# Typed-attention layer of a graph network: the update product with features on the partitions, a copy and four transposes

## The chip, the cores and the metric

The kernel runs on one core of one Trainium2 chip. A core has a matrix engine (TensorE, PE in the profile), a vector engine (VectorE, DVE), a scalar engine (ScalarE, ACT), GpSimd (POOL) and a queue for transfers (SyncE, SP). Each engine works through a queue of its own in order, and they wait for each other by semaphores. The metric is the device time of one execution in microseconds (us).

## The reference

Four layers of a graph network run one after the other over 50,000 nodes and 25,000 edges, sorted by target node, 128 features each. Each starts with a layer norm and a ReLU and adds its result to `x`. The change touches the third, typed attention:

```python
q = _typed_proj(x, Wq, bq, node_type); kk = _typed_proj(x, Wk, bk, node_type); vv = _typed_proj(x, Wv, bv, node_type)
# per edge: keys and values of the source through the matrix of the edge's type, query of the target
att = jnp.sum(qe * k_rel, axis=-1) * pri_e / SQRT_DK
att_exp = jnp.exp(att - seg_max[edge_dst]); denom = segment_sum(att_exp, edge_dst)
aggr = segment_sum(alpha[:, :, None] * msg, edge_dst)
h_new = _typed_proj(jax.nn.gelu(aggr, approximate=False), W_upd, b_upd, node_type)
out = h_new + x            # then a layer norm, and gamma and beta of the node's type
```

`_typed_proj` multiplies each row by the weight matrix of its node's type (three types) and adds that type's bias. The last one, with `W_upd`, is the update product.

## The kernel before, in words

Edges are worked on in groups of 512 (G), four tiles of 128 (T = 4); there are 50 groups in a layer of edges. Every engine has one list of steps for each layer, and `pipeline` runs through that list once for each group. Each step carries a lag: a step with lag 3 works on the group three behind the one with lag 0. The order in the lists is the order in the queues; nothing else sets it. Buffers are handed on by counting semaphores: `wait_ge` waits for a value, `freed` waits until a reader is done.

In the typed-attention layer, for each group, TensorE's list is: key product (lag 1), value product (1), spread of the attention weights (2), query product (1), turning of the reciprocal sums (2), the two relation products (1), gamma and beta of the type (2), attention sums (1), update product (2), and the transposes of the normalised source and target rows (0). A typed product is made by three masked copies of its input, one for each type, which VectorE writes (`masks`, L835), and three products added up in one PSUM bank, plus a product with a one-hot matrix for the bias (`typed`, L1410 and L1412).

The update product (`l2_update`, L1486 to L1494) is the exception: there the masked activations `gm` are the stationary operand and the weights `Wu` move, 128 columns at a time. So for each of the four tiles it issues three products (L1492) and the bias (L1493), and its result in bank 6 has edges on the partitions, as its reader needs it. The reader is `l2_sum` on VectorE (lag 3, L933), which adds the rows held back and takes their statistics.

VectorE's list is: masks of the source (1), one-hots of the types (1), masks of the target (1), residual sum (3), masks of the keys (1), denominator (2), masks of the values (1), reciprocal (2), shift of the last norm (3), aggregation (2), statistics of the rows gathered (0), next gather's indices, division (2), output rows (3), product of query and key (1), masks for the update (2), shift (0), maximum (1), gates (0). The key product waits for the first of them. ScalarE's list begins with the exponential (2) and ends with the copy of gamma and beta out of PSUM (2). GpSimd gathers and scatters rows.

Of the kernel before, what the change touches and what calls it, by code (L numbers as in the profile page):

```python
# [10 lines left out]
P = 128  # L11
D = 128
T = 4
G = P * T
H = 8
DK = D // H
K = 3
# [75 lines left out]
def gnn(nc, NP, EP, edge_ends, x, eidx, keys, skeys, etypes, ntype, w, scratch, out):  # L93
# [9 lines left out]
    with ctx:  # L103
# [10 lines left out]
        ident = sb("ident", [P, P])  # L114
# [32 lines left out]
        agg = sb("agg", [P, 2, G])  # L147
# [56 lines left out]
        ein = view([H, 2, G]); eo = view([H, 2, G]); den = view([H, 2, G]); rr = view([P, T, H]); rb = view([P, T, H, DK])  # L204
        aS = view([P, G]); vA = view([P, G]); nrm = view([P, G]); gT = view([P, G]); gm = view([P, K, G])
        o2 = view([P, T, D]); y2 = view([P, T, D])
        held = view([P, 2, T, D])
# [24 lines left out]
        def stage(prefix, groups, names, transfers, buffers=2):  # L232
# [8 lines left out]
            for n, total in transfers.items():  # L241
                if prefix + n not in pairs:
# [15 lines left out]
                        "gidx gate rst var sd ln vard sdd lnd h hd keep s d ms md oh k v q qc km vm kr m prod att "  # L258
                        "ein eo a ac c den dent rden rb r va agg nrm g gm u ubg ubgc hold var3 sd3 ln3 y row",
                        {"src": four, "dst": four, "scat": 2 * four, "keys": 16 * HALF, "types": 48 * HALF})  # L260
# [17 lines left out]
        def at(i, b):  # L278
            return i * 2 + b
# [201 lines left out]
        def _(dve):  # L481
# [316 lines left out]
            S2 = L["l2"]  # L798
# [24 lines left out]
            def l2_one_hots(i, b):  # L823

                g = at(i, b)
                dve.wait_ge(*S2["types"][b].count(48 * (i + 1)))
                freed(dve, S2["u"], g - 1)
                nc.vector.tensor_scalar(ohT[:, b].rearrange("p k e -> p (k e)"),
                                        tyb[0:K * K, b].rearrange("p k e -> p (k e)"), kind[:, 0:1], None, ALU.is_equal)\
                  .then_inc(S2["oh"].sem, 1)  # L830
# [92 lines left out]
            def l2_mask_upd(i, b):  # L923
                dve.wait_ge(*S2["g"].count(at(i, b) + 1))
                freed(dve, S2["u"], at(i, b))
                masks(tyb[:, b, 1, :], gT[:], gm, S2["gm"])
# [113 lines left out]
        def _(act):  # L1040
# [165 lines left out]
            def l2_hold(i, b):  # L1206
# [5 lines left out]
                nc.scalar.activation(held[:, 1], keep[:, b], ACT.Copy).then_inc(S2["hold"].sem, 1)  # L1212

            def l2_gain(i, b):
                freed(act, S2["row"], at(i, b))
                copy(S2, "ubg", at(i, b), gain[:], bank[:, 3:5, :].rearrange("p k (t d) -> p k t d", t=T), "ubgc")
            pipeline(act, HALF, [(None, lag, work) for lag, work in (
                (2, l2_exp), (3, l2_std3), (2, l2_weights), (2, l2_spread_rden), (3, l2_norm3), (1, l2_query),
                (0, l2_std), (2, l2_gelu), (2, l2_hold), (0, l2_norm), (0, keep_rows("l2", "hold")), (2, l2_gain))])
# [32 lines left out]
        def _(pe):  # L1252
# [232 lines left out]

            def l2_update(i, b):  # L1486
                g = at(i, b)
                pe.wait_ge(*S2["gm"].count(g + 1))
                for t in range(T):
                    c = slice(t * P, (t + 1) * P)  # L1490
                    for k in range(K):
                        nc.tensor.matmul(bank[:, 6, c], gm[:, k, c], Wu[:, k, :], start=(k == 0), stop=False)  # L1492
                    last = nc.tensor.matmul(bank[:, 6, c], ohT[:, b, 1, c], tparts[:, 3, :], start=False, stop=True)  # L1493
                last.then_inc(S2["u"].sem, 1)  # L1494
            pipeline(pe, HALF, [(None, lag, work) for lag, work in (
                (1, l2_key), (1, l2_value), (2, l2_spread), (1, l2_query), (2, l2_rden), (1, l2_relate), (2, l2_affine),
                (1, l2_att), (2, l2_update), (0, l2_turn))])
# [87 lines left out]
```

## Time and profile before

| | us |
|---|---|
| median of three runs | 4948.15 |
| lowest and highest | 4941.44, 4951.68 |
| profiled execution, from its first to its last instruction | 4947.5 |
| mean granted clock of TensorE over the span | 0.843 of full |
| busy over the span: TensorE, VectorE, GpSimd, ScalarE | 3743.5, 3767.0, 3311.4, 2384.2 |

The profile is of one execution. A row of a timeline says when a piece of work starts (us from the start of the span), how long it lasts, its engine, the line in the kernel, the operation, what it writes and reads and how often it was merged; in brackets stands the idle time of the engine before it and what ended it. All the layers' working buffers are views into one tensor, `arena`, so that name says little; the line does. A float product of TensorE shows as two instructions for each one in the code.

### The profile page before, as it was taken

How to read it: one execution, taken by the hardware profiler on the slowest of the kernel's cores; microseconds unless marked ns; L12 is line 12 of the kernel's file. 1: busy time of each engine (PE TensorE's matmuls, PEld its weight loads, DVE VectorE, ACT ScalarE, POOL GpSimd, SP SyncE). 2: the span in 40 equal slices, each digit the busy share in tenths (PEclk: the TensorE clock that was granted, in tenths of full speed). 3: DMA queues.
4: the chain of work that ended last, by engine and by line, in shares of the span. 5: the costliest groups of instructions: out<-in, count | busy, mean ns of one | idle time of the engine just before them, and what ended most of it. 6: DMA issues, size and time to landing. Idle time of an engine off the chain costs nothing. (4 is left out here: it accounts for less than half of the span.)

```text
span 4947.5 us, 79951 instructions
## 1 busy us (share of the span) xinstructions
PE 3743.5 (76%) x14561; PEld 1987.6 (40%) x14561; DVE 3767.0 (76%) x13713; ACT 2384.2 (48%) x5150; POOL 3311.4 (67%) x3225
## 2 busy tenths in 40 slices
PE   2357777688888878888886999999999994566664
PEld 0012222355555534444443444444444442333333
DVE  6778888666666578888885999999999994665554
ACT  0001111355555456666663555555555554555554
POOL 5767777677777766666665456566565646777776
PEclk9998888798999978888887999999999996666656
DMA  0014444455555544444554122222222221222221
GB/s 21 0 43 113 111 112 112 118 159 157 157 160 161 144 126 139 145 142 144 147 149 99 54 67 64 64 75 68 70 73 68 77 58 35 47 48 47 48 48 34
DMA packets 682550, 458.37 MB, mean 93 GB/s; under 512 B 163970, under 2 KB 603784, under 8 KB 682474
## 3 DMA queue, kind: packets, MB, share of 16 engines
q1 hardware_dynamic: 316074, 174.97, 13.8%
q0 software_dynamic: 102400, 151.49, 11.2%
q10 hardware_dynamic: 264000, 131.10, 8.8%
q14 instruction: 54, 0.44, 0.0%
q8 instruction: 22, 0.36, 0.0%
HBM read 279.77 MB, written 197.02 MB: 96 GB/s over the span
## 5 line engine op out<-in xcount | busy, mean ns | idle before, releaser
L444 POOL DMA_INDIRECT mem_x<-row,sidx x600 | 630.2, 1050 | 561.6 <-DVE row L670 348.9
L438 POOL DMA_INDIRECT xs<-mem_x,gidx x600 | 626.4, 1044 | 322.2 <-issue 190.1
L438 POOL DMA_INDIRECT xd<-mem_x,gidx x600 | 611.4, 1019 | 183.0 <-issue 176.0
L412 POOL DMA_INDIRECT arena<-in_ntype,arena x400 | 405.9, 1015 | 171.4 <-issue 92.2
L444 POOL DMA_INDIRECT out_x<-row,sidx x400 | 407.9, 1020 | 139.7 <-issue 121.0
L1053 ACT ACTIVATE arena<-bank 128x512 f32<-128x512 f32 (+1 forms) x300 | 199.5, 665 | 509.4 <-PE bank L1518 193.3
L1048 ACT ACTIVATE arena<-arena 128x128 f32<-128x128 f32 x800 | 329.4, 482 | 182.5 <-DVE arena L498 180.1
L1048 ACT ACTIVATE hs<-xs,nb,rs 128x128 f32<-128x128 f32 x800 | 328.6, 481 | 152.6 <-DVE nb L498 145.8
L1361 PE MATMUL bank<-arena,ident 128*128 128x512 f32 x400 | 271.4, 766 | 166.0 <-ACT arena L1048 165.7
L835 DVE SCALAR_TENSOR_TENSOR arena<-arena,bank 128x512 f32<-128x512 f32 (+1 forms) x600 | 371.9, 670 | 15.7 <-PE bank L1412 8.6
L1255 PE MATMUL bank<-ident,hs 128*128 128x128 f32 x800 | 166.3, 343 | 233.0 <-ACT hs L1048 232.6
L429 POOL DMA_INDIRECT mem_rec<-arena x200 | 215.6, 1078 | 116.7 <-DVE arena L622 59.9
L1311 PE MATMUL bank<-arena 128*128 128x400 f32 x400 | 216.2, 626 | 85.0 <-DVE arena L609 63.1
L1043 ACT ACTIVATE sd<-mv,epsc 128x4 f32<-128x4 f32 x400 | 111.3, 296 | 343.2 <-DVE mv L491 342.6
L438 POOL DMA_INDIRECT xs<-in_x,gidx x200 | 209.6, 1048 | 71.1 <-issue 62.1
L1048 ACT ACTIVATE hd<-xd,nb,rs 128x128 f32<-128x128 f32 x600 | 244.8, 478 | 0.0
L438 POOL DMA_INDIRECT xd<-in_x,gidx x200 | 200.1, 1000 | 61.0 <-issue 61.0
L487 DVE BATCH_NORM_STATS2 stats<-xd 128x6 f32<-128x128 f32 x600 | 130.9, 281 | 132.2 <-DMA xd<-mem_x,gidx 122.0
L1410 PE MATMUL bank<-arena,Wq 128*128 128x512 f32 x300 | 229.2, 926 | 0.0
L1281 PE MATMUL bank<-arena 128*128 128x400 bf16 x200 | 102.9, 514 | 162.1 <-DVE arena L561 162.0
L1410 PE MATMUL bank<-arena,Wk 128*128 128x512 f32 x300 | 152.5, 647 | 92.8 <-DVE arena L835 92.8
L487 DVE BATCH_NORM_STATS2 stats<-xs 128x6 f32<-128x128 f32 x800 | 171.0, 274 | 60.9 <-DMA xs<-in_x,gidx 36.0
(228 smaller groups left out, 9876.9 us busy)
## 6 DMA issues: line engine op xcount, KB each, us to landing
mem_x<-arena ACTq DMA_DIRECT2D x300, 256.0 KB
arena<-in_x SPq DMA_DIRECT2D x200, 256.0 KB
kb<-in_keys SPq DMA_DIRECT2D x150, 256.5 KB
mem_x2n<-arena ACTq DMA_DIRECT2D x100, 256.0 KB
arena<-mem_x2n SPq DMA_DIRECT2D x100, 256.0 KB
out_x<-arena ACTq DMA_DIRECT2D x100, 256.0 KB
arena<-mem_edge_kinds SPq DMA_DIRECT2D x100, 256.0 KB, 3.5
arena<-in_skeys SPq DMA_DIRECT2D x200, 64.0 KB, 2.9
```

Source lines behind the costliest of these rows:

```text
L412: pool.indirect_dma_start(out=tyi[:, m, k:k + 1], out_offset=None, in_=ntype, in_offset=bass.IndirectOffsetOnAxis(ap=recs[:, m, k:k + 1], ...
L429: pool.indirect_dma_start(out=rec, out_offset=bass.IndirectOffsetOnAxis(ap=posi[:, m:m + 1], axis=0), in_=recs[:, m, :], in_offset=None).t ...
L438: pool.indirect_dma_start(out=dst[:, t, :], out_offset=None, in_=table, in_offset=bass.IndirectOffsetOnAxis(ap=index[:, t:t + 1], axis=0), ...
L444: pool.indirect_dma_start(out=table, out_offset=bass.IndirectOffsetOnAxis(ap=sidx[:, b, t:t + 1], axis=0), in_=row[:, b, t, :], in_offset= ...
L487: last = nc.vector.bn_stats(out=st[:, t, :], in_=src[:, t, :])
L835: last = nc.vector.scalar_tensor_tensor(out=dst_[:, k, :], in0=types_, scalar=float(k), in1=src, op0=ALU.is_equal, op1=ALU.mult)
L1048: last = nc.scalar.activation(dst[:, t, :], src[:, t, :], func, bias=n_[:, t:t + 1], scale=r_[:, t:t + 1])
L1053: nc.scalar.activation(dst, src, func, **kw).then_inc(S[ready].sem, 1)
L1255: last = nc.tensor.transpose(dst[:, t * P:(t + 1) * P], src[:, t, :], ident[:])
L1311: nc.tensor.matmul(bank[:, 6 + m % 2, 0:NHI], OLT[:, m % 2, :], table[:], start=True, stop=True)\
L1361: return nc.tensor.matmul(bank[:, n, :], ident[:], src.rearrange("p t d -> p (t d)"), start=True, stop=False)
L1410: nc.tensor.matmul(bank[:, n, :], W[:, k, :], cols[:, k, :], start=(k == 0), stop=False)
```

## The change

The update product changes sides. `Wu` becomes the stationary operand and all 512 columns of a masked copy move at once, so three products and one for the bias do for the group, and the result has features on the partitions. It signals `uf`. ScalarE copies it into a new buffer `uF` (`l2_updated`, first in its list, lag 3) and signals `ufc`. TensorE turns it back with four transposes into the same PSUM bank (`l2_rows`, second in its list, lag 3), and those signal `u`, for which the residual sum waits as before. VectorE's waits for the buffers `ohT` and `gm` go to `uf`.

```diff
@@ -256,7 +257,7 @@
-                        "ein eo a ac c den dent rden rb r va agg nrm g gm u ubg ubgc hold var3 sd3 ln3 y row",
+                        "ein eo a ac c den dent rden rb r va agg nrm g gm uf ufc u ubg ubgc hold var3 sd3 ln3 y row",
@@ -824,7 +825,7 @@
-                freed(dve, S2["u"], g - 1)
+                freed(dve, S2["uf"], g - 1)
@@ -922,7 +923,7 @@
-                freed(dve, S2["u"], at(i, b))
+                freed(dve, S2["uf"], at(i, b))
@@ -1211,11 +1212,15 @@
+            def l2_updated(i, b):
+                freed(act, S2["u"], at(i, b))
+                copy(S2, "uf", at(i, b), uF[:], bank[:, 6, :], "ufc")
...
-                (2, l2_exp), (3, l2_std3), (2, l2_weights), (2, l2_spread_rden), (3, l2_norm3), (1, l2_query),
+                (3, l2_updated), (2, l2_exp), (3, l2_std3), (2, l2_weights), (2, l2_spread_rden), (3, l2_norm3), (1, l2_query),
@@ -1484,16 +1489,21 @@
             def l2_update(i, b):
                 g = at(i, b)
                 pe.wait_ge(*S2["gm"].count(g + 1))
+                for k in range(K):
+                    nc.tensor.matmul(bank[:, 6, :], Wu[:, k, :], gm[:, k, :], start=(k == 0), stop=False)
+                nc.tensor.matmul(bank[:, 6, :], tparts[:, 3, :], ohT[:, b, 1, :], start=False, stop=True)\
+                  .then_inc(S2["uf"].sem, 1)
+
+            def l2_rows(i, b):
+                pe.wait_ge(*S2["ufc"].count(at(i, b) + 1))
                 for t in range(T):
-                    c = slice(t * P, (t + 1) * P)
-                    for k in range(K):
-                        nc.tensor.matmul(bank[:, 6, c], gm[:, k, c], Wu[:, k, :], start=(k == 0), stop=False)
-                    last = nc.tensor.matmul(bank[:, 6, c], ohT[:, b, 1, c], tparts[:, 3, :], start=False, stop=True)
+                    last = nc.tensor.transpose(bank[:, 6, t * P:(t + 1) * P], uF[:, t * P:(t + 1) * P], ident[:])
                 last.then_inc(S2["u"].sem, 1)
             pipeline(pe, HALF, [(None, lag, work) for lag, work in (
-                (1, l2_key), (1, l2_value), (2, l2_spread), (1, l2_query), (2, l2_rden), (1, l2_relate), (2, l2_affine),
+                (1, l2_key), (3, l2_rows), (1, l2_value), (2, l2_spread), (1, l2_query), (2, l2_rden), (1, l2_relate), (2, l2_affine),
                 (1, l2_att), (2, l2_update), (0, l2_turn))])
```

TensorE's queue before, from the attention sums (L1454) of one group over the update (L1492, L1493) and the transposes of the next group's rows (L1255) to the key (Wk) and value (Wv) products; the names in brackets are the semaphores waited for:

```order
L1454 MATMUL bank<-arena,head 8x512 [waits edge_nrm,edge_prod]
L1492 MATMUL bank<-Wu,arena 128x128 [waits edge_gm]
L1492 MATMUL bank<-Wu,arena 128x128 x2
L1493 MATMUL bank<-tparts,arena 128x128
...
L1255 MATMUL bank<-ident,hs 128x128 [waits edge_ac,edge_h]
...
L1255 MATMUL bank<-ident,hd 128x128 [waits edge_agg,edge_hd]
...
L1410 MATMUL bank<-arena,Wk 128x512 [waits edge_prod,edge_ms]
L1410 MATMUL bank<-arena,Wk 128x512 x2
L1412 MATMUL bank<-arena,tparts 128x512 [waits edge_oh]
L1410 MATMUL bank<-arena,Wv 128x512 [waits edge_ubgc]
```

The same place after the change:

```order
L1459 MATMUL bank<-arena,head 8x512 [waits edge_nrm,edge_prod]
L1496 MATMUL bank<-arena,Wu 128x512 [waits edge_gm]
L1496 MATMUL bank<-arena,Wu 128x512 x2
L1497 MATMUL bank<-arena,tparts 128x512
L1260 MATMUL bank<-ident,hs 128x128 [waits edge_ac,edge_h]
...
L1260 MATMUL bank<-ident,hd 128x128 [waits edge_agg,edge_hd]
...
L1415 MATMUL bank<-arena,Wk 128x512 [waits edge_prod,edge_ms]
L1415 MATMUL bank<-arena,Wk 128x512 x2
L1417 MATMUL bank<-arena,tparts 128x512 [waits edge_oh]
L1503 MATMUL bank<-ident,arena 128x128 [waits edge_ufc]
L1503 MATMUL bank<-ident,arena 128x128 x3
L1415 MATMUL bank<-arena,Wv 128x512 [waits edge_ubgc]
```

Four rounds of three products and a bias have become one, and four transposes (L1503) that wait for ScalarE's copy stand between the key and the value product, behind the key product's wait for the source masks (`edge_ms`). `u` is signalled there and no longer at the end of the update.

ScalarE's queue before, from the copy of the target rows (L1079) to the table load for the last norm; the copy of 128x1024 is that of gamma and beta:

```order
L1079 ACTIVATE keep<-xd 128x512 [waits edge_hold,edge_dst_1]
L1053 ACTIVATE arena<-bank 128x1024 [waits edge_ubg,edge_row]
L1053 ACT_TABLE_LOAD [waits edge_ein,edge_den]
L1053 ACTIVATE arena<-arena 8x1024 [waits edge_c]
L1043 ACT_TABLE_LOAD
```

And after the change:

```order
L1080 ACTIVATE keep<-xd 128x512 [waits edge_hold,edge_dst_1]
L1054 ACTIVATE arena<-bank 128x1024 [waits edge_ubg,edge_row]
L1054 ACTIVATE arena<-bank 128x512 [waits edge_uf,edge_u]
L1054 ACT_TABLE_LOAD [waits edge_ein,edge_den]
L1054 ACTIVATE arena<-arena 8x1024 [waits edge_c]
L1044 ACT_TABLE_LOAD
```

The copy of the update product (128x512, waiting for `uf`) has come between that of gamma and beta and the exponential.

## Rows read from the trace of the kernel before

**Rows 1.** The page: span, and VectorE's busy tenths in 40 equal slices.
```profile
span 4947.5 us, 79951 instructions
...
DVE  6778888666666578888885999999999994665554
```

**Rows 2.** Busy time by stretch: us; PE, PEld, DVE, ACT, POOL busy; PEclk, DMA share, GB/s.
```profile
2715.10:4040.50 1325.40, 1237.37 (x4466) 617.93 (x4466) 1235.58 (x3133) 723.12 (x1264) 783.71 (x740) 0.92 0.23 68
```

**Rows 3.** Timeline of PE, key products of eight groups: start, us, engine, line, operation [idle before].
```profile
2715.06 4.81 PE L1410 MATMUL bank<-arena,Wk 128*128 128x512 f32 x6 [5.04 <-DVE arena L835]
2744.52 2.84 PE L1410 MATMUL bank<-arena,Wk 128*128 128x512 f32 x6 [1.59 <-DVE arena L835]
...
2939.70 4.32 PE L1410 MATMUL bank<-arena,Wk 128*128 128x512 f32 x6 [2.07 <-DVE arena L835]
...
2996.81 2.84 PE L1410 MATMUL bank<-arena,Wk 128*128 128x512 f32 x6 [2.02 <-DVE arena L835]
...
3307.14 2.84 PE L1410 MATMUL bank<-arena,Wk 128*128 128x512 f32 x6 [1.77 <-DVE arena L835]
3335.07 2.84 PE L1410 MATMUL bank<-arena,Wk 128*128 128x512 f32 x6 [2.03 <-DVE arena L835]
...
3503.51 4.53 PE L1410 MATMUL bank<-arena,Wk 128*128 128x512 f32 x6 [2.11 <-DVE arena L835]
...
4068.04 2.84 PE L1410 MATMUL bank<-arena,Wk 128*128 128x512 f32 x6 [1.59 <-DVE arena L835]
```

**Rows 4.** Timeline of DVE, group of the key product at 3307.14.
```profile
3305.22 1.86 DVE L835 SCALAR_TENSOR_TENSOR arena<-arena,bank 128x512 f32<-128x512 f32 x3
...
3307.68 1.86 DVE L835 SCALAR_TENSOR_TENSOR arena<-arena,bank 128x512 f32<-128x512 f32 x3
3309.47 0.67 DVE L933 TENSOR_TENSOR arena<-arena,bank 128x512 f32<-128x512 f32 x1
...
3311.49 1.85 DVE L835 SCALAR_TENSOR_TENSOR arena<-arena,bank 128x512 f32<-128x512 int32 x3
...
3325.84 1.88 DVE L835 SCALAR_TENSOR_TENSOR arena<-arena 128x512 f32<-128x512 f32 x3
```

**Rows 5.** Timeline of PE, the same group, from the update ahead of it.
```profile
3300.18 0.94 PE L1492 MATMUL bank<-Wu,arena 128*128 128x128 f32 x6
...
3304.27 0.66 PE L1255 MATMUL bank<-ident,hs 128*128 128x128 f32 x4
3304.77 0.60 PE L1255 MATMUL bank<-ident,hd 128*128 128x128 f32 x4
...
3309.91 0.38 PE L1412 MATMUL bank<-arena,tparts 9*128 9x512 bf16 x1
3310.23 2.84 PE L1410 MATMUL bank<-arena,Wv 128*128 128x512 f32 x6
...
3313.23 1.02 PE L1461 MATMUL bank<-arena,headT 8*128 8x512 f32 x2
...
3315.83 4.54 PE L1410 MATMUL bank<-arena,Wq 128*128 128x512 f32 x6
...
3320.62 0.66 PE L1475 MATMUL bank<-ident,arena 128*128 128x128 f32 x4
3321.11 2.74 PE L1416 MATMUL bank<-arena,Ra 128*128 128x512 f32 x6
```

**Rows 6.** Timeline of ACT, the same group.
```profile
3304.12 1.00 ACT L1053 ACTIVATE arena<-bank 128x1024 f32<-128x1024 f32 x1
...
3306.43 1.06 ACT L1053 ACTIVATE arena<-arena 8x1024 f32<-8x1024 f32 x1
...
3314.34 0.60 ACT L1053 ACTIVATE arena<-bank 128x512 f32<-128x512 f32 x1 [2.43 <-PE bank L1461]
```

**Rows 7.** Timeline of DVE, key masks of the group whose key product starts at 3052.56.
```profile
3057.45 1.88 DVE L835 SCALAR_TENSOR_TENSOR arena<-arena,bank 128x512 f32<-128x512 int32 x3 [0.45 <-PE bank L1412]
```

**Rows 8.** Waits from 2600 to 4150: engine, line, waited for: us, times, longest.
```profile
DVE arena L933 <- PE bank L1493: 6.4, 2, 5.8
```

More of the change, by code:

```diff
@@ L205, in gnn @@
         aS = view([P, G]); vA = view([P, G]); nrm = view([P, G]); gT = view([P, G]); gm = view([P, K, G])
+        uF = view([P, G])
         o2 = view([P, T, D]); y2 = view([P, T, D])
```

## The prediction

> **What bounds the kernel now.** I read the page first: the span is 4947.5 us, and the row of DVE shows its fullest stretch from the 22nd to the 33rd of the 40 slices [rows 1]. That is the typed-attention stage, the only one that the change touches. The busy time over that stretch (48 groups of edges less a little) comes next: in 1325.4 us TensorE is busy 1237.37, VectorE 1235.58, ScalarE 723.12 and GpSimd 783.71 [rows 2]. Two engines stand at 93%, so shares don't say which of them sets the pace; the order within a group must.
>
> For that I took the timeline of TensorE, filtered on the first product of each group (the key product, Wk). It has 50 such rows, of which eight stand here. From the start at 2744.52 to that at 4068.04 are 47 groups [rows 3]: 1323.52 / 47 = 28.16 us a group. Before each of these products TensorE sat idle for a mask from VectorE, 1.59 to 2.11 us. Twelve of the 47 groups take 29.0 to 29.3 us, the other 35 some 27.8 (28.16 x 47 - 12 x 29.2, over 35). The group from 3307.14 to 3335.07 is one of the latter (27.93).
>
> In the timeline of VectorE for that group no piece has more than 0.2 us of idle time before it: mask of the source rows at 3305.22, one-hots, mask of the target rows at 3307.68, residual sum (L933) at 3309.47, masks of the keys at 3311.49, masks for the update at 3325.84 [rows 4]. So VectorE sets the pace: whatever delays it by a microsecond in each group costs a microsecond a group, unless it is made good by a wait that it had anyway.
>
> TensorE runs without a gap from the key product to the transposes of the next group (3333.04, which is 2.03 us ahead of 3335.07), and then waits for VectorE [rows 3, 5]. Where the twelve long groups come from: in four of them the key product took 4.32 to 4.53 us instead of 2.84 [rows 3], TensorE being at half clock; in the other eight the half clock on the query product lasted longer. In the group looked at here, the query product takes 4.54 us at half clock where Wv, of the same size, takes 3.00 with its bias and up to the next instruction [rows 5]. VectorE's wait in a long group with a slow key product is short, 0.45 us before the masks of the keys [rows 7], as those masks normally have over 1 us in hand: key product ready at about 3310.3, masks at 3311.49 [rows 4, 5].
>
> **The change part by part.**
>
> The update product itself. Now it takes from 3300.18 to the next instruction at 3304.27, 4.09 us [rows 5]. The new form is Wv's: three float products with 512 columns moving and a one-hot product. Wv takes from 3310.23 to 3313.23, 3.00 us [rows 5]. TensorE saves 1.09 us a group.
>
> The four transposes. The same four, of rb, take from 3320.62 to 3321.11, 0.49 us, and their last result is there 0.66 us after the start [rows 5]. Net on TensorE: -1.09 + 0.49 = -0.60 us a group. Since TensorE already waits for VectorE in each group, this is worth nothing by itself; at the most it shortens the twelve long groups (1.4 us each).
>
> The ScalarE copy. A copy of 128x512 out of PSUM takes 0.60 us [rows 6]. ScalarE is half idle [rows 2]. It now stands behind the gain copy (3304.12 to 3305.12) and ahead of the exponential, whose table load and work move by 0.60 us, so that they end at about 3308.1 instead of 3307.49 [rows 6]; their reader on TensorE comes behind Wv at 3313.23 [rows 5], so 5 us cover it. The copy itself ends at about 3305.7, which is 4.5 us before TensorE needs it. If that cover were gone, each microsecond over it would be paid in full.
>
> Where the transposes stand. This is the part that costs. They are queued behind the key product of the following group, and the residual sum on VectorE waits for them. The old update was over when the next instruction began at 3304.27, 5 us before the sum started at 3309.47. In the new order the key product can start only once VectorE's source mask is done (3307.14), and its bias starts at 3309.91; the next instruction follows 0.32 us behind such a bias (3309.91 to 3310.23), which puts the transposes at 3310.23, their result at 3310.23 + 0.66 = 3310.89, and VectorE goes on at about 3310.94, with 0.05 for the signal [rows 3, 5] (the 0.05 is an estimate). Between the source mask and the sum VectorE has only the one-hots and the target mask, 2.4 us of work, so it stands still for 3310.94 - 3309.47 = 1.47 us [rows 4]. Behind the sum on VectorE wait the key masks, the maximum, and in the end the next source mask, on which the next key product hangs: nothing gives the time back. Bounds: not under 1.25 (if the result takes only the 0.49 us that the transposes occupy and the signal nothing), and over 1.47 whenever the key product is slow.
>
> A group at full clock on the key path is then 27.8 + 1.47 = 29.27 us. The delays of the twelve long groups, with TensorE 0.60 + 1.47 us earlier relative to VectorE, vanish.
>
> The clock on the key path. TensorE's idle time before the key product grows. The update masks end at 3325.84 + 1.88 + 1.47 = 3329.19; the update runs to 3332.2, the transposes of the next group take 1.1 (3304.27 to 3305.37) to 3333.3; the next key product starts at 3335.07 + 1.47 = 3336.54. Idle: 3.24 us instead of 2.03 [rows 3 to 5]. In the trace of before, of the 34 steady key products with under 1.9 us idle ahead none was slow; of the 14 with 2.02 to 2.11 four were slow, 1.48 to 1.69 us longer; the one with 5.04 was slow too (4.81 us) [rows 3]. A slow key product was half hidden; now all of it stands on VectorE's path. With 3.24 us idle I take three groups in four as slow (an estimate between 4 in 14 and all), at 1.3 us each, a little under 1.48 as part of a half-clock stretch can fall into the idle time: 0.98 us a group. Ends: nothing, and 1.6 in every group.
>
> The Trainium skill, TensorE: Matmul & The Clock Gate, in the section on how the oscillation bites in real kernels, says that an engine that waits between bursts of products is put back to half rate, and pays for it again in each burst. The rows above agree for the wait of 5.04 us and in part for those of 2.1 us. By that rule every group would be slow (the second rival below).
>
> Sum: 29.27 + 0.98 - 28.16 = +2.09 us a group. The first two groups wait for data and are left out: 48 x 2.09 = +100 us. Against the profiled execution of 4947.5 us (0.65 us under the median of 4948.15) this gives 5048 us. The other stages don't change.
>
> **The rivals.**
>
> *The stall alone*, the clock staying as good as it was: 48 x (29.27 - 28.16) = +53 us, 5001 us. For it: ten of the 14 key products with some 2 us idle ahead ran at full clock. Against it: 3.24 us is more than any of these had. Chance 0.25.
>
> *Every key product at half clock* at 1.6 us: 48 x (29.27 + 1.6 - 28.16) = +130 us, 5078 us. For it: the wait of 5.04 us. It is also what the page named above would have. Chance 0.15.
>
> *TensorE is the bound and VectorE follows*: then the 0.60 us saved in a group counts, -29 us, 4919 us. For it: TensorE's busy share is as high, and the source mask starts only 0.3 us behind the transposes that it reads (3304.93 and 3305.22). Against it: VectorE's row has no wait, TensorE's has one in each group [rows 3, 4]. It decides if the sum doesn't start later behind the key product than the present 2.33 us (3307.14 to 3309.47), that is if the four transposes come ahead of the key product or the sum has other work ahead of it; the order of the queues speaks against both. Chance 0.04.
>
> The forecast (stall, and half clock in most groups) has the remaining 0.56, with a range of its own of 5018 to 5066 us.
>
> **How the numbers follow.** What this kernel's runs can tell from no change is 0.2%, 10 us. All cases but the last are slower by far more: slower 0.95, within 0.2% 0.02 (gains of the long groups against a stall that is mostly hidden), faster 0.03. The range of 8 in 10 takes the stall alone in with its lower bound nearly (a stall of 1.25 us gives 4991) and reaches up to the case of all slow keys: 4992 to 5083 us.
>
> **What would show it.** In the profile of the changed kernel: VectorE's residual sum with a wait of about 1.5 us (3 where the key is slow) for the transposes in each group, some 70 to 150 us in all, where there were 6.4 us in two groups [rows 8]; the interval between key products at 29.3 us or, with a slow key, 30.4 to 31; idle time of about 3.2 us before each key product; key products of 4 us and over in most groups; four transposes and an update of 3.0 us; ScalarE's copy without anyone waiting for it. I am wrong if the sum finds its rows ready (then the time is near or under that of before), or if the key products stay at 2.84 us (5001 us).

## The result and the profile after

| | before | after |
|---|---|---|
| median, us | 4946.57 (4 runs, 4941.44 to 4951.68) | 5079.27 (4 runs, 5077.30 to 5087.38) |
| ratio, 95% interval | | 1.0272 (1.0257 to 1.0287) |
| profiled execution, us | 4947.5 | 5085.2 |

The change makes the kernel 2.7% slower, 133 us. The page of the changed kernel, its span and the slices of TensorE, VectorE and TensorE's clock, against [rows 1]:

```profile
span 5085.2 us, 78390 instructions
...
PE   2357777688888788888886888888888885556655
...
DVE  6778888666666588888876888888888885665664
...
PEclk9998888798999788788877888888888886766665
```

The stretch of nines in VectorE's row, which runs from the 23rd slice to the 33rd, has become one of eights. Busy time and clock from the second key product to the last, 48 groups (us; PE, PEld, DVE, ACT, POOL busy; PEclk), against [rows 2], whose stretch has 47:

```profile
2724.30:4203.20 1478.90, 1311.00 (x3741) 575.64 (x3741) 1264.87 (x3199) 761.86 (x1339) 793.30 (x748) 0.88 0.22 62
```

VectorE is busy for 86% of it where it was for 93%, and the granted clock of TensorE fell from 0.92 to 0.88. The key products (timeline of TensorE) are the measure of a group's length, as in [rows 3]:

```profile
2753.19 2.84 PE L1415 MATMUL bank<-arena,Wk 128*128 128x512 f32 x6 [2.28 <-DVE arena L836]
...
3343.00 2.84 PE L1415 MATMUL bank<-arena,Wk 128*128 128x512 f32 x6 [1.71 <-DVE arena L836]
...
3373.29 4.34 PE L1415 MATMUL bank<-arena,Wk 128*128 128x512 f32 x6 [2.37 <-DVE arena L836]
...
4203.17 2.84 PE L1415 MATMUL bank<-arena,Wk 128*128 128x512 f32 x6 [2.29 <-DVE arena L836]
```

From 2753.19 to 4203.17 are 47 groups, 1449.98 / 47 = 30.85 us each, against 28.16. Over 48 groups that is 129 us, which is the loss but for the few us by which runs differ. From the 13th group on two kinds take turns: one of 30.30 us with a key product at full clock and one of 31.14 us with a slow one. In all, 25 of 47 key products are slow.

In VectorE's timeline the residual sum (L934) now has a wait in both kinds, where [rows 4] had none, and the maximum (L877) has one in the groups with a fast key product:

```profile
3343.44 1.86 DVE L836 SCALAR_TENSOR_TENSOR arena<-arena,bank 128x512 f32<-128x512 f32 x3
3346.95 0.69 DVE L934 TENSOR_TENSOR arena<-arena,bank 128x512 f32<-128x512 f32 x1 [1.65 <-PE bank L1503]
...
3350.76 1.27 DVE L891 TENSOR_TENSOR_SCAN arena<-arena 8x512 f32<-8x512 f32 x1
...
3366.84 0.14 DVE L877 COPY arena<-arena 8x1 f32<-8x1 f32 x1 [0.63 <-PE bank L1459]
...
3378.57 0.69 DVE L934 TENSOR_TENSOR arena<-arena,bank 128x512 f32<-128x512 f32 x1 [2.88 <-PE bank L1503]
```

The sum waits for the transposes (L1503). With a fast key product it waits 1.65 us, with a slow one 2.88. TensorE's timeline of the same group shows what comes behind, against [rows 5]:

```profile
3345.77 0.38 PE L1417 MATMUL bank<-arena,tparts 9*128 9x512 bf16 x1
3346.08 0.66 PE L1503 MATMUL bank<-ident,arena 128*128 128x128 f32 x4
3346.57 2.74 PE L1415 MATMUL bank<-arena,Wv 128*128 128x512 f32 x6
...
3352.17 1.59 PE L1473 MATMUL bank<-ident,arena 8*128 8x8 f32 x8 [0.82 <-DVE arena L891]
3353.69 5.49 PE L1415 MATMUL bank<-arena,Wq 128*128 128x512 f32 x6
...
3366.73 2.85 PE L1496 MATMUL bank<-arena,Wu 128*128 128x512 f32 x6
3369.51 0.39 PE L1497 MATMUL bank<-arena,tparts 9*128 9x512 bf16 x1
3369.83 0.66 PE L1260 MATMUL bank<-ident,hs 128*128 128x128 f32 x4
```

The transposes start 0.31 us behind the start of the key bias and hold TensorE for 0.49 us. The update with its bias takes 3.10 us (3366.73 to 3369.83). One wait is new: the small turns of the denominator (L1473) wait 0.82 us for VectorE's denominator scan (L891), which stands behind the residual sum and is late with it. Behind that idle time the query product runs wholly at half clock, 5.49 us, the attention sums come late, and VectorE waits 0.63 us for them at L877. The waits in sum, from 2600 to 4700 us (engine, line, what ended it: us, times, longest; so in all the experiments):

```profile
DVE arena L934 <- PE bank L1503: 122.0, 50, 6.6
...
PE bank L1473 <- DVE arena L891: 34.9, 48, 0.9
...
DVE arena L877 <- PE bank L1459: 20.7, 29, 2.3
...
DVE arena L836 <- PE bank L1260: 9.4, 19, 1.6
```

The sum waited for 6.4 us before [rows 8] and waits for 122.0 now. The last line belongs to the groups with a slow key product, from the 13th group on. In them the query product is at full clock and the update at half clock (4.48 us), so the transposes of the next group's rows are late, and VectorE waits 0.43 us for them ahead of its next source mask.

### The profile page after: what moved, and what is told of

It is laid out like the page before. It is cut to its first block and busy times, and to the rows that moved or that the text cites. A ratio compares the mean times of both kernels' runs of the same rounds, so it can differ in the third digit from the quotient of the medians.

```text
span 5085.2 us, 78390 instructions
## 1 busy us (share of the span) xinstructions
PE 3809.7 (75%) x13711; PEld 1938.3 (38%) x13711; DVE 3777.5 (74%) x13713; ACT 2408.3 (47%) x5200; POOL 3312.1 (65%) x3225
## 5 line engine op out<-in xcount | busy, mean ns | idle before, releaser
L439 POOL DMA_INDIRECT xs<-mem_x,gidx x600 | 608.0, 1013 | 330.5 <-issue 194.9
L439 POOL DMA_INDIRECT xd<-mem_x,gidx x600 | 623.1, 1038 | 182.8 <-issue 176.1
L1054 ACT ACTIVATE arena<-bank 128x512 f32<-128x512 f32 x350 | 223.7, 652 | 450.8 <-PE bank L1528 192.8
L1415 PE MATMUL bank<-arena,Wk 128*128 128x512 f32 x300 | 186.9, 772 | 108.9 <-DVE arena L836 108.9
L1054 ACT ACTIVATE arena<-arena 128x512 f32<-128x512 f32 (+1 forms) x200 | 147.4, 737 | 161.3 <-DVE arena L902 157.4
L1415 PE MATMUL bank<-arena,Wq 128*128 128x512 f32 x300 | 218.4, 886 | 0.0
```

The source lines that it names most:

```text
L439: pool.indirect_dma_start(out=dst[:, t, :], out_offset=None, in_=table, in_offset=bass.IndirectOffsetOnAxis(ap=index[:, t:t + 1], axis=0), ...
L1054: nc.scalar.activation(dst, src, func, **kw).then_inc(S[ready].sem, 1)
L1415: nc.tensor.matmul(bank[:, n, :], W[:, k, :], cols[:, k, :], start=(k == 0), stop=False)
```

## The experiments

Each is the changed kernel with one edit, unless it says otherwise. Ratios are to the kernel before, run beside it on the same chip.

**Is it the place of the transposes?** First, ahead of the key product:

```diff
-                (1, l2_key), (3, l2_rows), (1, l2_value), (2, l2_spread), ...
+                (3, l2_rows), (1, l2_key), (1, l2_value), (2, l2_spread), ...
```

> The changed kernel with one edit: the four transposes stand ahead of the key product in TensorE's queue, not behind it. Theory (VectorE stands still because the transposes are queued behind the key product): the sum finds its rows ready, its wait goes from 115 us to under 10, a group takes 27.6 to 28.1 us, the time is 4920 to 4950 us, at or a little under the kernel before. Rival (the new form, the copy or the transposes cost the time wherever they stand): 5040 us or more. Rival (the clock alone, by TensorE's longer idle time): half of the loss stays, some 5010 us.

Measured: 4951.91 us against 4954.03, ratio 0.9995 (0.9986 to 1.0005). TensorE's wait for the copy, in sum and in one group, and the key product behind it:

```profile
PE bank L1503 <- ACT arena L1054: 47.8, 44, 1.2
```

```profile
3134.02 0.66 PE L1503 MATMUL bank<-ident,arena 128*128 128x128 f32 x4 [1.17 <-ACT arena L1054]
3135.51 2.84 PE L1415 MATMUL bank<-arena,Wk 128*128 128x512 f32 x6 [0.83 <-DVE arena L836]
```

The residual sum waits in the last two groups only, as it did before. The transposes now wait about 1.1 us for ScalarE's copy, in time that TensorE has to spare anyway. With the copy, the transposes and the new form all in place, the whole loss is gone, so it came from the place of the transposes. But this edit does two things at once: it takes VectorE's standstill away, and it splits TensorE's idle time into two shorter stretches (1.17 and 0.83 us) with work between them. How much each was worth is for the experiments below. The range expected was 4920 to 4950 and the value lies 2 us above it; the group is as long as before, 28.18 us, with six slow key products of 47. TensorE's 0.60 us a group bought nothing.

Then the other way, behind the value product:

```diff
-                (1, l2_key), (3, l2_rows), (1, l2_value), (2, l2_spread), ...
+                (1, l2_key), (1, l2_value), (3, l2_rows), (2, l2_spread), ...
```

> The changed kernel with the four transposes behind the value product, one product later. Theory: the wait of the sum grows by the value product, 2.96 us at full clock, in each group, from 1.65 or 2.88 to 4.6 or more, 50 times: about +145 us on the changed kernel, 5225 us (5190 to 5260). Rival (the place doesn't matter): 5080 us, as the changed kernel.

Measured: 5307.47 us, ratio 1.0713 (1.0691 to 1.0734). The waits:

```profile
DVE arena L934 <- PE bank L1503: 325.0, 50, 7.7
...
PE bank L1473 <- DVE arena L891: 164.3, 48, 3.6
...
DVE arena L877 <- PE bank L1459: 36.0, 47, 2.3
```

The direction is the theory's, the size isn't: +228 us on the changed kernel where +145 was expected (some 218 by the two ratios, since the runs were on different chips). The group is 35.58 us long, 4.73 more than in the changed kernel. The value product accounts for 3 us of that; it ran at full clock. The sum's wait grew by 4.1 us a group, (325.0 - 122.0) / 50, and its further 1.1 us come from the key product: 43 of 47 were slow here (25 in the changed kernel), 21 of them wholly at half clock. The remaining 0.6 us or so is spread over later waits, of which the list shows that at L877 (36.0 us against 20.7).

**Can VectorE work in the gap?** The denominator scan moved ahead of the sum:

```diff
-                (1, l2_mask_src), (1, l2_one_hots), (1, l2_mask_dst), (3, l2_sum),
-                (1, l2_mask_k), (2, l2_den), ...
+                (1, l2_mask_src), (1, l2_one_hots), (1, l2_mask_dst), (2, l2_den), (3, l2_sum),
+                (1, l2_mask_k), ...
```

> The changed kernel with one edit on VectorE: the denominator scan (1.27 us, ready long before) moved from behind the key masks to ahead of the residual sum, into the time in which VectorE stands still. Theory: the wait of the sum falls by 1.2 us in each group (1.65 to about 0.4) and TensorE's wait for the denominator (0.65 to 0.82 us in each group) goes; 50 x 1.2 = 60 us and up to 50 x 0.5 = 25 us more: 4995 to 5025 us. Rival (the sum's wait is not what lengthens the group): no change, 5080 us.

Measured: 5026.92 us, ratio 1.0148 (1.0120 to 1.0176), 2 us above the range expected. The sum's wait fell to 74.0 us and TensorE's for the denominator is no longer in the list. The sum's wait is 0.2 us in groups with a fast key product, as expected, and 1.8 to 3.4 us in those with a slow one, which was not expected to count so much. TensorE's idle time before the key product is longer (2.64 us on average against 2.15), and 27 of 47 key products are slow:

```profile
3156.78 4.20 PE L1415 MATMUL bank<-arena,Wk 128*128 128x512 f32 x6 [2.66 <-DVE arena L836]
3186.62 5.48 PE L1415 MATMUL bank<-arena,Wk 128*128 128x512 f32 x6 [2.94 <-DVE arena L836]
```

**Is the new form at fault by itself?** Without the copy and the transposes; the residual sum reads the update product as it is, with features on the partitions. The kernel leaves the turning back out, so it doesn't compute the layer; it is of use for its time alone:

```diff
-                (3, l2_updated), (2, l2_exp), ...
+                (2, l2_exp), ...
-                (1, l2_key), (3, l2_rows), (1, l2_value), ...
+                (1, l2_key), (1, l2_value), ...
-                dve.wait_ge(*S2["u"].count(g + 1))
+                dve.wait_ge(*S2["uf"].count(g + 1))
```

> The changed kernel without ScalarE's copy and without the four transposes: the residual sum reads the update product as it is, features on the partitions, so this part of the computation is left out. It shows the new form of the product alone. Theory: TensorE has 1.09 us less in each group and VectorE waits for nothing new; VectorE's work is 27.5 to 27.8 us a group, so the time is 4915 to 4945 us, 0 to 30 us under the kernel before. Rival (fewer columns and loads make TensorE's clock worse by themselves): above 4960 us.

Measured: 5023.43 us, ratio 1.0131 (1.0110 to 1.0152). That is the great miss among the expectations: 1.09 us less for TensorE in each group, no new item to wait for, and 1.3% slower. The rival had it right as to the time. The key products of three groups in a row:

```profile
3153.54 5.49 PE L1415 MATMUL bank<-arena,Wk 128*128 128x512 f32 x6 [3.02 <-DVE arena L836]
3184.01 5.48 PE L1415 MATMUL bank<-arena,Wk 128*128 128x512 f32 x6 [2.80 <-DVE arena L836]
3214.51 4.23 PE L1415 MATMUL bank<-arena,Wk 128*128 128x512 f32 x6 [2.66 <-DVE arena L836]
```

TensorE is done sooner, sits idle for 2.7 us in place of 1.8, and then 43 of 47 key products are slow, 20 of them wholly at half clock (5.49 us instead of 2.84). VectorE waits for them at the key masks, and again behind them for the small turns of the denominator:

```profile
DVE arena L836 <- PE bank L1417: 45.6, 44, 2.7
...
DVE arena L900 <- PE bank L1473: 35.3, 45, 4.1
```

A group takes 29.85 us. The two waits together, 80.9 us, are about the 79 us (47 x 1.69) by which the groups are longer than before.

**The clock taken away.** The same kernel, with the turning back left out as above, and three products that nobody reads in front of the wait:

```diff
             def l2_key(i, b):
                 g = at(i, b)
-                pe.wait_ge(*S2["ms"].count(g + 1))
                 freed(pe, S2["prod"], g)
+                for _ in range(3):
+                    nc.tensor.matmul(bank[:, 2, 0:K * D], Wk[:, 0, :], Wq[:].rearrange("p k d -> p (k d)"), start=True, stop=True)
+                pe.wait_ge(*S2["ms"].count(g + 1))
```

> The new form of the product alone (the residual sum reads it as it is, without the copy and the transposes: that part of the computation is left out), plus three products of 384 columns that nobody reads, ahead of the key product's wait, where TensorE sat idle 2.7 us a group. They take about 1.9 us. Theory (the form alone was 69 us slower than the kernel before because TensorE's longer idle time brought 43 of 47 key products to half clock): key products at 2.84 us in nearly all groups, a group at 27.5 to 28.1 us in place of 29.85, the time 4925 to 4955 us though TensorE does more. Rival (the new form costs time of its own): no gain, 5023 us or more.

Measured: 4933.90 us, ratio 0.9962 (0.9946 to 0.9977). With 1.9 us more to do for TensorE in each group the kernel became 1.7% faster (1.0131 to 0.9962). Its key products in the same stretch:

```profile
3143.80 2.74 PE L1415 MATMUL bank<-arena,Wk 128*128 128x512 f32 x6
3171.41 2.84 PE L1415 MATMUL bank<-arena,Wk 128*128 128x512 f32 x6 [0.87 <-DVE arena L836]
```

None of 47 is slow, and a group takes 27.99 us. So the loss of the form alone was the clock's: the same form with more work in the idle time has none of it.

The same with two such products on the changed kernel itself:

```diff
             def l2_key(i, b):
                 g = at(i, b)
-                pe.wait_ge(*S2["ms"].count(g + 1))
                 freed(pe, S2["prod"], g)
+                for _ in range(2):
+                    nc.tensor.matmul(bank[:, 2, 0:K * D], Wk[:, 0, :], Wq[:].rearrange("p k d -> p (k d)"), start=True, stop=True)
+                pe.wait_ge(*S2["ms"].count(g + 1))
```

> The changed kernel plus two products of 384 columns that nobody reads, ahead of the key product's wait (about 1.3 us in 1.7 to 2.4 us of idle time). It separates the standstill of VectorE from the clock. Theory (both count): key products at full clock in most groups, the wait of the sum 1.65 us in each group and seldom 2.9 or more; a group at 29.3 to 30.3 us in place of 30.85; 5005 to 5055 us. Rival (all of it is the queue order, the clock has no part): 5080 us or more.

Measured: 5029.56 us, ratio 1.0157 (1.0140 to 1.0174), a group 29.92 us. No key product is slow, and the sum still waits:

```profile
DVE arena L934 <- PE bank L1505: 77.6, 50, 7.1
...
PE bank L1475 <- DVE arena L891: 35.0, 48, 0.9
DVE arena L877 <- PE bank L1461: 22.3, 30, 2.3
```

Two kinds of groups are left but for a few between. One, about 16 of 47, takes 29.3 to 29.6 us, near the 29.27 of the prediction. The other, 27 of 47, takes mostly 30.3 to 30.4: its query product lasts over 5 us and VectorE waits for the attention sums. Whether TensorE's wait for the denominator (35.0 us) is what makes the query product slow for longer was tried with both edits at once, the scan ahead and the two products:

```diff
-                (1, l2_mask_dst), (3, l2_sum), (1, l2_mask_k), (2, l2_den), ...
+                (1, l2_mask_dst), (2, l2_den), (3, l2_sum), (1, l2_mask_k), ...
-                pe.wait_ge(*S2["ms"].count(g + 1))
                 freed(pe, S2["prod"], g)
+                for _ in range(2):
+                    nc.tensor.matmul(bank[:, 2, 0:K * D], Wk[:, 0, :], Wq[:].rearrange("p k d -> p (k d)"), start=True, stop=True)
+                pe.wait_ge(*S2["ms"].count(g + 1))
```

> The changed kernel with both: the denominator scan ahead of the residual sum on VectorE, and two products of 384 columns that nobody reads ahead of the key product's wait. Theory (what is left of the loss is VectorE's standstill behind the key product and the clock, and TensorE's wait for the denominator is what makes the half clock on the query product long): the sum waits 0.2 to 0.4 us, key products at 2.84 us, TensorE's wait for the denominator gone and query products over 5 us in under 10 of 47 groups where the fillers alone left 27; a group at 28.1 to 28.6 us, 4945 to 4975 us. Rival (the long half clock on the query product has another cause, such as the fillers themselves): over 20 of 47 such groups, 4985 us or more.

Measured: 4966.34 us, ratio 1.0021 (1.0011 to 1.0031), a group 28.42 us. The sum waits for 17.0 us in all, eight of 47 query products last over 5 us:

```profile
DVE arena L934 <- PE bank L1505: 17.0, 43, 6.7
DVE arena L877 <- PE bank L1461: 11.7, 15, 2.3
```

With the slow key products, most of the sum's wait and TensorE's wait for the denominator undone together, 0.2% remains.

**A version that beats both.** Transposes first, and one product that nobody reads in each of the two idle stretches, 0.64 us each:

```diff
-                (1, l2_key), (3, l2_rows), (1, l2_value), ...
+                (3, l2_rows), (1, l2_key), (1, l2_value), ...
             def l2_rows(i, b):
+                used(pe, S2["prod"], at(i, b) + 2, NGE)
+                nc.tensor.matmul(bank[:, 2, 0:K * D], Wk[:, 0, :], Wq[:].rearrange("p k d -> p (k d)"), start=True, stop=True)
                 pe.wait_ge(*S2["ufc"].count(at(i, b) + 1))
             def l2_key(i, b):
                 g = at(i, b)
-                pe.wait_ge(*S2["ms"].count(g + 1))
                 freed(pe, S2["prod"], g)
+                nc.tensor.matmul(bank[:, 2, 0:K * D], Wk[:, 0, :], Wq[:].rearrange("p k d -> p (k d)"), start=True, stop=True)
+                pe.wait_ge(*S2["ms"].count(g + 1))
```

> The transposes ahead of the key product, and one product of 384 columns that nobody reads (0.64 us each) ahead of the wait for the copy and another ahead of the key product's wait. Theory: the six slow key products of 47 go, long groups of 29.3 us become 27.9, a group takes 27.8 to 27.95 us in place of 28.18: 4925 to 4945 us, 10 to 15 us under the kernel before. Rival (the clock falls by the products with 8 rows, whatever stands before the key product): no change against the order without them, ratio 0.9995.

Measured: 4937.21 us against 4950.86, ratio 0.9973 (0.9962 to 0.9984), 14 us faster than the kernel before. No key product is slow. Six groups of 28.8 to 29.1 us are left, whose query products last 5.49 us, and five of 28.3 to 28.5 with an update at half clock, so the mean group is 28.02 us, above the 27.8 to 27.95 expected. That is 0.14 us under the kernel before, some 7 us over the stage; where the other 7 of the 14 us come from, these runs don't show.

Does the kernel before gain as much from such products, so that the new form has no part in it?

```diff
-                pe.wait_ge(*S2["ms"].count(g + 1))
                 freed(pe, S2["prod"], g)
+                for _ in range(2):
+                    nc.tensor.matmul(bank[:, 2, 0:K * D], Wk[:, 0, :], Wq[:].rearrange("p k d -> p (k d)"), start=True, stop=True)
+                pe.wait_ge(*S2["ms"].count(g + 1))
```

> The kernel before with two products of 384 columns that nobody reads ahead of the key product's wait (1.3 us in 1.6 to 2.1 us of idle time). Theory: the four slow key products of 47 go, the eight groups with a long half clock on the query product stay: 4 x 1.3 us, ratio 0.998 to 1.000. Rival: the half clock moves to another product and nothing is gained, or the query product is slow for longer, ratio 1.000 to 1.005.

Measured: 4953.98 us, ratio 1.0005 (0.9995 to 1.0015); the rival was right. The key products are all fast, but the half clock turns up elsewhere. TensorE in the group of the key product at 3195.08:

```profile
3203.77 2.84 PE L1410 MATMUL bank<-arena,Wq 128*128 128x512 f32 x6
...
3213.91 1.02 PE L1456 MATMUL bank<-arena,head 128*8 128x512 f32 x2 [0.70 <-DVE arena L867]
3215.72 1.38 PE L1494 MATMUL bank<-Wu,arena 128*128 128x128 f32 x6 [0.78 <-DVE arena L835]
...
3217.24 1.65 PE L1494 MATMUL bank<-Wu,arena 128*128 128x128 f32 x6
...
3222.62 1.11 PE L1255 MATMUL bank<-ident,hs 128*128 128x128 f32 x4
```

The query product was at full clock, so TensorE was early, waited twice (0.70 and 0.78 us), and the old update ran at half clock: 6.90 us from 3215.72 to 3222.62 instead of 4.09. The transposes of the next group's rows came late with it, and VectorE waited for them; such waits in sum:

```profile
DVE arena L835 <- PE bank L1255: 20.0, 15, 3.2
```

This group took 31.5 us. Where the new form ran at half clock in the version with transposes first, it and its bias took 4.5 to 4.8 us, and those groups took 28.3 to 28.5 us, half a microsecond over the others. With the same number of products that nobody reads in both, the new form and its transposes are worth 4953.98 - 4937.21 = 17 us, of which the 47 groups show 16 (28.37 - 28.02 = 0.35 us each).

**One miss more.** Two further products of that kind among those with eight rows, ahead of the query product:

```diff
                 nc.tensor.matmul(bank[:, 0, :], headT[:], eo[:, 0, :], start=True, stop=True).then_inc(S2["a"].sem, 1)
+                nc.tensor.matmul(bank[:, 4, 0:K * D], Wk[:, 0, :], Wq[:].rearrange("p k d -> p (k d)"), start=True, stop=True)
                 used(pe, S2["md"], g + 2, NGE)
                 nc.tensor.matmul(bank[:, 1, :], headT[:], eo[:, 1, :], start=True, stop=True).then_inc(S2["c"].sem, 1)
...
                 pe.sem_inc(pe_turn, 1)
+                nc.tensor.matmul(bank[:, 4, 0:K * D], Wk[:, 0, :], Wq[:].rearrange("p k d -> p (k d)"), start=True, stop=True)
                 for t in range(T):
```

> The version with the transposes first and two fillers, plus two more products of 384 columns that nobody reads among the products with 8 rows (one between the two spreads, one ahead of the small turns of the denominator), 1.28 us more on TensorE. Theory (the half clock of the query product comes from what TensorE does in the 3 us ahead of it, products with 8 rows and of 8 columns): query products at 2.84 us in most groups, which gives TensorE 1.7 us for 1.28, the six long groups go: 4925 to 4937 us, ratio 0.995 to 0.998. Rival (only idle time counts, and there is none there): query products at 4.5 us as before and 1.28 us more on TensorE, so that it becomes the bound: 4960 us or more.

Measured: 5069.50 us, ratio 1.0229 (1.0215 to 1.0243). 13 of 47 query products ran at full clock and most of the rest were as slow as ever, and there is a new wait, since the turned denominator, which VectorE reads at L900, is later by what the two products took. TensorE's timeline:

```profile
3210.79 1.02 PE L1468 MATMUL bank<-arena,headT 8*128 8x512 f32 x2
3211.74 0.91 PE L1469 MATMUL bank<-Wq,Wk 128*128 128x384 f32 x2
...
3213.63 0.91 PE L1475 MATMUL bank<-Wq,Wk 128*128 128x384 f32 x2
3214.47 1.05 PE L1477 MATMUL bank<-ident,arena 8*128 8x8 f32 x8
```

From the first spread product to the small turns it is 3.68 us (3210.79 to 3214.47), where it was 1.72 in the kernel before (3313.23 to 3314.95): the two products cost 1.96 us there and not the 1.28 expected. And the wait:

```profile
DVE arena L900 <- PE bank L1477: 130.8, 50, 5.3
```

That wait, 130.8 us, is about the time lost against the version without the two products (132 us, or 127 by the ratios). Products of full size among the small ones didn't keep the clock up in most groups, and idle time there was none; what puts the query product at half clock stays open.

## Why the prediction was right, and where it was not

| step | predicted | measured |
|---|---|---|
| standstill of the sum, key at full clock | 1.47 us | 1.38 to 1.65 us |
| the same, key slow | 2.8 us (1.47 + 1.3) | 2.88 us, up to 4.34 in early groups |
| update product with bias | 3.00 us | 3.10 us |
| four transposes on TensorE | 0.49 us | 0.49 us |
| ScalarE's copy | hidden | hidden; nobody waits for it |
| slow key products | 3 in 4 | 25 in 47 |
| idle time before the key product | 3.24 us | 1.71 (key then fast) and 2.37 us (key then slow), mean 2.15 |
| group at full clock on the key path | 29.27 us | 30.30 us |
| mean group | 30.25 us | 30.85 us |
| time | 5048 us | 5079 us |

The time lies in the prediction's wide range, 4992 to 5083 us, but above the 5018 to 5066 of its own case, the standstill with half clock in most groups. The mechanism was the one forecast, one step of it was wrong, and two errors of opposite sign partly made up for each other, which was luck.

*The standstill* was right in place and near in size. It came from reading which engine has no idle time at all [rows 4], not from busy shares, which were equal [rows 2]. In the groups at full clock of the alternating stretch it was 1.65 and not 1.47 us, because the sum starts 0.21 us behind the last transpose's end (3346.74 to 3346.95), where the prediction took 0.05 for the signal.

*The step that failed* is the sentence that with TensorE earlier relative to VectorE the delays of the twelve long groups vanish. I moved the sum by 1.47 us and did not follow what stands behind it on VectorE. The denominator scan does, and TensorE waits for it: 0.82 us of idle time among products that already do little. The query product then lasted 5.49 us in the groups with a fast key product (5.09 to 5.49 in the first ones), and VectorE waited for the attention sums, 0.63 us. The trace of before had the warning in it. VectorE's scan:

```profile
3313.26 1.27 DVE L890 TENSOR_TENSOR_SCAN arena<-arena 8x512 f32<-8x512 f32 x1
```

and TensorE's turns of the denominator, which read it:

```profile
3314.95 0.95 PE L1468 MATMUL bank<-ident,arena 8*128 8x8 f32 x8
```

The scan ended at 3314.53, with 0.42 us to spare, and it was going to be 1.47 us later. The full-clock group was 1.03 us longer than summed up: 0.63 us of it is that wait at L877, 0.18 the longer standstill, and the rest, some 0.2, small pieces that weren't traced. Putting the scan ahead took TensorE's wait away, and with the fillers as well the long query products went from 27 to 8.

*The size of the idle time* was wrong as well: I let TensorE run at full clock in the update and gave it the old half clock in the query product. In the measured pattern the half clock took 1.0 us more of the query product in one kind of group and 1.6 us of the update in the other (4.48 us instead of 2.85), so TensorE came to the key product later. Within the changed kernel the shorter idle time (1.71 us) always stood ahead of a fast key product in the alternating groups, and the longer (2.37 us) ahead of a slow one; that this is why 25 in 47 were slow and not 3 in 4 is likely, but not shown, and across kernels the idle time alone doesn't decide (with the scan first 27 of 47 at a mean of 2.64 us, with the form alone 43 of 47 at 2.70). A slow group is only 31.14 - 30.30 = 0.84 us longer than a fast one: the sum waits 1.23 us more, VectorE waits 0.43 for the transposes of the next rows, and the 0.63 at L877 falls away, which with small pieces makes the 0.84. The two errors are of opposite sign. The slow groups add 25/47 x 0.84 = 0.45 us to the mean where I had 0.98; against that stand the 1.03 us that were missing. That is +0.50; with the irregular first groups the mean came out 30.85 - 30.25 = 0.60 us above the sum, and 48 x 0.60 = 29 of the 31 us between 5048 and 5079.

*The clock* was rightly taken as the second term, from four slow key products of 48. What I did not see is how strong it is by itself. The form alone, without the standstill, cost 1.3%, and the same with fillers gained 0.4%. In six versions:

| ratio to before | idle time left as it is | idle time filled |
|---|---|---|
| no copy, no transposes | 1.0131 | 0.9962 |
| transposes behind the key product | 1.0272 | 1.0157 |
| transposes ahead of the key product | 0.9995 | 0.9973 |

The rival of the standstill alone (5001 us) fell, since half of the key products were slow; with fillers, where none was slow, the kernel is at 5029.56, still above it, because of the long query products. The rival of all slow keys fell: it named 5078 us, nearly the measured time, but by another way, since only half of the key products were slow. That TensorE is the bound fell as well: with the form alone less work for it made the kernel slower, and then more work made it faster.

The rule of the Trainium skill, in TensorE: Matmul & The Clock Gate, on how the oscillation bites, says that an engine which waits between bursts pays the half rate again in each. Its example waits 3 to 5 us for a transfer between bursts of 2 us, so the step from there to every key product of this kernel was the prediction's. With the form alone the rows nearly agree (43 of 47 slow, mean idle time 2.7 us), with the scan first and in the changed kernel about half of them do (27 of 47 at 2.64 us, 25 of 47 at 2.15 us), and in the kernel before few do (4 of 47 at 1.8 us).

## What to carry to other kernels

When work is moved behind another item in a queue, ask what that item itself waits for: here a result that had been ready 5 us early came to depend on a product which starts only once the reader's own engine has done its masks, and an engine with no idle time stood still in every group. Then follow the delay down the reader's list, item by item, to whoever waits for each. And on an engine whose clock follows its activity, time saved ahead of a wait is not free: look at what runs right behind the wait, and try a few products that nobody reads before you believe that an improvement is a loss or the other way round.

## What the runs showed of the hardware

Less work on TensorE made the kernel slower where TensorE waits once in each group: 1.09 us less raised the mean group from 28.16 to 29.85 us, by key products that ran at 1.2 instead of 2.4 GHz, 20 of 47 wholly (5.49 us instead of 2.84) and 23 in part. Products that nobody reads in the idle time, 0.64 us each, kept all 47 key products at full clock in each of the six kernels in which some stood ahead of them. They don't remove the half clock from the group: in the kernel before it went to the update product in seven groups of 47 (5.55 to 7.18 us with its bias where 4.09 is usual). How often a key product was slow did not follow the mean idle time ahead of it alone: 27 of 47 at 2.64 us, 43 of 47 at 2.70 us. And in the changed kernel the groups fell into a strict alternation of 30.30 and 31.14 us from the 13th on, slow key product after fast, where the kernel before mostly had a long group every third or fourth time.
